# Embedding gathers issued five sequences ahead instead of three, in a six-slot buffer

### What does this kernel compute?

```python
h = _L0_tok_ref(x, emb_2, emb_3, emb_4, proj_w, proj_b)      # three rows table[ids] of 128 per token, concatenated, @ proj_w.T + proj_b
h = h + _L0_attn_ref(_layernorm(h), basis, q_coeffs, k_coeffs, v_coeffs, o_coeffs, decay_logit, out_scale)
h = h + _L0_ffn_ref(_layernorm(h), w_gate, w1, w2, w3, w_sg, w_su, w_sd)

# in _L0_ffn_ref
scores = xf @ w_gate.T
top_vals, top_idx = jax.lax.top_k(scores, TOP_K)             # TOP_K = 6
expert_weights = jax.nn.softmax(top_vals, axis=-1)
x1 = jax.nn.silu(jnp.einsum('td,eid->tei', xf, w1))
x3 = jnp.einsum('td,eid->tei', xf, w3)
y = jnp.einsum('tei,eid->ted', x1 * x3, w2)
routed = jnp.einsum('ted,te->td', y, comb)
shared = jax.nn.silu(xf @ w_sg.T) * (xf @ w_su.T) @ w_sd.T
return (routed + shared).reshape(orig_shape)
```

### What was edited?

One constant is changed. `GATH_RING` sets three things at once: the slots of the buffer `gath` and of its semaphores (four become six), the number of sequences whose embeddings are issued before the first round (`embed(0)` to `embed(2)` become `embed(0)` to `embed(4)`), and the distance in the rounds (`embed(t + 3)` becomes `embed(t + 5)`). An `embed(s)` in a round t waits for TensorE to have read sequence t - 1, before and after. The number of gathers stays the same; the last of them is issued in round 26 instead of 28.

```diff
--- before.py
+++ after.py
@@ -45,7 +45,7 @@
 SLOTS = 8
 XN_RING, RANK_RING, RES_RING, ACC_RING, YG_RING = 4, 2, 2, 4, 8
 X_RING, W_RING, Y_RING = 3, 4, 4
-GATH_RING = 4
+GATH_RING = 6
 LAYOUTS = 2
 BUFS = 3
 ZERO_BLOCKS, ZERO_COLS = 64, 2 * QUAD * P
```

### Where does the old version spend its time?

How to read it: one execution, slowest core, us unless ns; L and a number is a source line. 1 busy time by engine, 2 the same in 40 slices (tenths; PEclk the granted TensorE clock), 3 DMA queues, 4 the chain that set the end, 5 groups by cost and what they waited for, 6 DMA issues and landing times.

```text
span 2481.7 us, 42864 instructions
## 1 busy us (share of the span) xinstructions
PE 1469.6 (59%) x11377; PEld 1165.6 (47%) x11377; DVE 1372.1 (55%) x6253; ACT 704.3 (28%) x1474; POOL 1854.9 (75%) x1940
## 2 busy tenths in 40 slices
PE   4555566777667766677777776556665555554000
PEld 3444455555545555555566565445544444443000
DVE  5567666666666556666656666566653333333222
ACT  1111233343223333333333333223332222222000
POOL 6777777767677777777777777777777777777776
PEclk8777788888778777788888887778887766776555
DMA  6974336656537776666678887747888888887222
GB/s 234 395 262 146 98 113 184 193 171 177 166 96 224 223 215 172 188 181 180 181 222 244 235 229 227 211 122 233 235 250 255 252 244 242 245 248 211 70 73 61
DMA packets 570883, 490.53 MB, mean 198 GB/s; under 512 B 59793, under 2 KB 527506, under 8 KB 570642
## 3 DMA queue, kind: packets, MB, share of 16 engines
q1 hardware_dynamic: 509202, 361.85, 48.1%
q0 software_dynamic: 61440, 125.95, 18.3%
HBM read 298.81 MB, written 188.74 MB: 196 GB/s over the span
## 4 chain that ended last, share of the span: by engine, by line
POOL 35%; PE 20%; DVE 16%; issue 15%; DMA 5%; SPq 5%; DVEq 3%; ACT 1%; POOLq 0%
POOL y_got L508 18%; POOL x_dram L497 11%; POOL gath L484 5%; DMA x_rows<-x_dram 4%; PE ps_u L1045 4%; PE ps_b L948 3%; SPq L406 2%; PE ps_y L1055 2%; PE ps_x L910 2%; PE ps_e L1011 2%; DVE xn L704 2%; SPq L402 1%; PE ps_a L973 1%; DVE spent L858 1%; DVE stats L682 1%
## 5 line engine op out<-in xcount | busy, mean ns | idle before, releaser
L497 POOL DMA_INDIRECT x_dram<-xn,idx x768 | 752.3, 980 | 259.6 <-issue 232.0
L508 POOL DMA_INDIRECT y_got<-y_dram,idx x768 | 728.8, 949 | 234.1 <-issue 232.9
L1045 PE MATMUL ps_u<-x_cols,w_exp 128*64 128x128 f32 x4352 | 393.8, 338 | 146.2 <-DVE hid L879 144.3
L484 POOL DMA_INDIRECT gath<-emb,ids x384 | 367.6, 957 | 118.2 <-issue 115.7
L1045 PEld LDWEIGHTS ps_u<-x_cols,w_exp 128*64 128x64 f32 x4352 | 312.6, 172 | 207.5 <-issue 203.5
L870 DVE SCALAR_TENSOR_TENSOR acc<-y_got,weight,acc 128x128 f32<-128x128 f32 x768 | 270.9, 353 | 227.9 <-DMA y_got<-y_dram,idx 168.4
L910 PE MATMUL ps_x<-ident,x_rows 128*128 128x128 f32 x1088 | 210.5, 326 | 271.0 <-DMA x_rows<-x_dram 270.5
L879 DVE TENSOR_TENSOR hid<-gated,ps_u 128x256 f32<-128x256 f32 x272 | 113.4, 417 | 394.2 <-ACT gated L548 393.8
L910 PEld LDWEIGHTS ps_x<-ident,x_rows 128*128 128x128 f32 x1088 | 151.6, 167 | 339.5 <-DMA x_rows<-x_dram 297.2
L544 ACT ACTIVATE x_cols<-ps_x 128x512 f32<-128x512 f32 x272 | 162.1, 596 | 406.2 <-PE ps_x L910 404.2
L1055 PE MATMUL ps_y<-w_exp,hid 64*128 64x128 f32 x2176 | 242.2, 352 | 0.8 <-ACT y_rows L558 0.8
(11 more groups left out here) (165 smaller groups left out, 2179.3 us busy)
## 6 DMA issues: line engine op xcount, KB each, us to landing
w_exp<-experts SPq DMA_DIRECT2D x1088, 128.0 KB
x_rows<-x_dram SPq DMA_DIRECT2D x272, 256.0 KB
y_dram<-y_rows SPq DMA_DIRECT2D x272, 256.0 KB
x_dram<-y_rows SPq DMA_DIRECT2D x12, 4096.0 KB, 27.9
x_dram<-xn,idx POOLq DMA_INDIRECT x768
y_got<-y_dram,idx POOLq DMA_INDIRECT x768
out<-res SPq DMA_DIRECT2D x32, 256.0 KB
acc<-out SPq DMA_DIRECT2D x32, 256.0 KB, 4.4
```

What stands on the lines that cost most here:

```text
L484: pool.indirect_dma_start(gath[:, s % GATH_RING, n, c, :], None, emb[n], bass.IndirectOffsetOnAxis(ap=ids[:, n, at:at + 1], axis=0)).then_ ...
L497: pool.indirect_dma_start(x_dram[g % BUFS], bass.IndirectOffsetOnAxis(ap=idx[:, s, c, k:k + 1], axis=0), xn2[:, s % XN_RING, c, :], None). ...
L508: pool.indirect_dma_start(y_got[:, r % YG_RING, k, :], None, y_dram[g % BUFS][0:QUADS[g] * QUAD * P, :], bass.IndirectOffsetOnAxis(ap=idx[ ...
L1045: last = pe.matmul(ps_u[above, at], w_exp[:, q % W_RING, j, half * INTER:(half + 1) * INTER], chunk(x_cols[:, q % 2, :], j), start=True, s ...
```

### How fast was the old version?

| | |
|---|---|
| time, median of 3 runs | 2481.24 us (2478.87 to 2483.46) |
| profiled execution, own time | 2483.45 us |
| its span in the profile | 2481.7 us |
| PE busy | 1469.6 us, 59% |
| DVE busy | 1372.1 us, 55% |
| ACT busy | 704.3 us, 28% |
| POOL busy | 1854.9 us, 75%, 1940 instructions |
| mean granted TensorE clock | 0.768 of full speed |

### What did the forecast say?

The prediction took GpSimd's issue stream of 1920 indirect DMAs to bound the kernel. It took all 27.3 us of waits for idx off 2481.2 us, giving 2453.9, and predicted 2454 us, range 2450 to 2470.

### Faster or slower?

New time over old: 0.9923, so faster.

| | before | after |
|---|---|---|
| time, median | 2480.27 us (2478.87 to 2483.46, 4 runs) | 2461.62 us (2456.20 to 2466.89, 4 runs) |
| profiled execution, own time; span | 2483.45; 2481.7 us | 2456.20; 2454.5 us |
| ratio of times | | 0.9923 (0.9897 to 0.9948) |

The changed kernel takes 0.8% less. Its profiled execution is the fastest of the four; they lie 10.7 us apart, those of before 4.6 us.

A forecast was written before the change was run, and what follows sets the result against it.

The forecast's parts named there:

- GpSimd bounds the kernel, though it reads as 75% busy: Whole span: issue of 1920 indirect DMAs sets the time, busy time and gaps together 2460.6 of 2481.7 us.
- Two sequences of embeddings ahead of the first scatters, 30.5 us of work, cover 27.3 us of waits: Before about 700 us: 24 DMAs moved ahead of the first send remove all waits for idx, 27.3 us.
- Behind the starved stretch GpSimd stands a few us later, and gets 30.5 us back when the embeddings end two rounds sooner: From about 700 us: GpSimd some 3 us later than before, then 30.5 us regained once the embeddings end.
- Nothing of it is lost: At the end: the gain is kept whole, as GpSimd alone sets the last 180 us with TensorE idle.
- The strongest way to the other side: Fuller rounds and delayed sends make quads late, GpSimd waits as much as gained, rounds slip 5 us: about 2487; slower 0.03.
- the late squeeze: Follow-up theory, beyond 1550 us: scatters come too close behind their idx, so longer executions show waits of 3 to 10 us.

### Why was the prediction right, and what it missed?

**The main cause.** GpSimd's stream of 1920 indirect DMAs sets the time, and the change took away the time in which that stream stood still. In the kernel before, the scatters of six sequences waited for their indices from VectorE, 27.3 us in all, of which 25.5 us lie beyond the gap of 0.3 us that every DMA has ahead of it; in the changed kernel nothing beyond that gap is left, and the span fell from 2481.7 to 2454.5 us. Over eight profiled executions, of seven kernels, the span less these waits and less the busy time of the DMAs is 607.3 to 608.3 us.

**GpSimd bounds the kernel, though it reads as 75% busy: right.** Each indirect DMA takes 0.95 to 0.98 us and has a gap of 0.3 us behind it, 1.27 us together, which makes 40 in 50 us. The kernel issues that in nearly all of its span. The Trainium skill, Perfetto Trace Analysis, "DMA Instruction — SWDGE (GPSIMD)", says that the profiler's end of such an instruction is the end of writing descriptors and not the end of the transfer. The trace agrees: a gather of embeddings ends after 0.94 us, and where the trace shows a landing it comes 3.2 us (median) after the start. The issue rate is 41 in 50 us between 2300 and 2350 us with the DMA engines 28% busy, and 41 between 1950 and 2000 us at 82%, so it is not set by the moving of data. The Trainium skill, Perfetto Trace Analysis, "Identifying the Most-Contended Engine", takes an engine's occupancy as a fair measure of how near it is to its limit; here the measurement decides otherwise, since with 76% busy GpSimd's waits longer than such a gap came to 7.3 us of 2454.5 (5.7 and 1.6 us, both at the start).

**Two sequences of embeddings ahead of the first scatters, 30.5 us of work, cover 27.3 us of waits: right, and by size.** In the starved rounds, without fetches, GpSimd has 36 DMAs, 46 us, and the rest of the round takes 49 to 52 us, so it loses 3 to 5 us of distance each round. The changed kernel begins with 28.2 us between an index and its scatter, has 34.9 at sequence 5 and 6.6 us left at sequence 12, when the fetches begin. In the kernel before the single waits in this stretch were 3.3 to 5.8 us, a little wider than the 4 to 6 that were read into it. With one sequence more of lead instead of two, 15.3 us of work, 13.0 us of waits (12.1 beyond the gap) stayed and the kernel took 2467.5 us. With the embeddings three sequences ahead as before, and five ahead only from round 14 on, it took 2480.3 us, the time before (ratio 0.9995, 0.9985 to 1.0004): more slots and an earlier end of the embeddings are worth nothing alone, within 4 us. "By size" needs one correction: taking all 27.3 us off counts the gap of 0.3 us in each of six waits as time to be won, which makes the sum 1.8 us too low. The DMAs' own busy time fell by 1.6 us, which was not forecast, so the two nearly cancel; that is luck.

**Behind the starved stretch GpSimd stands a few us later, and gets 30.5 us back when the embeddings end two rounds sooner: right.** The first scatter of sequence 12 started at 686.6 us against 682.3, so 4.3 us later where 3 were forecast, and that of sequence 27 at 1601 against 1628, 27 us earlier.

**Nothing of it is lost: this term was too small, and most likely it is why the point 2454 lay 8 us under the median of 2461.6 us.** The sum took the loss in the late rounds as nil and named it only as what may eat some. It judged the room there by TensorE's busy time, 54 us of a round of 76. That reading was off: by the times at which VectorE writes the indices (1389.5, 1457.3, 1525.7 and 1594.5 us) the experts' part and VectorE took about 68 us for a round of up to 11 blocks of four in the kernel before already, of which TensorE is busy 48, and the 76 us are GpSimd's own round with embeddings. Where the embeddings have ended, a round of fetches and scatters costs GpSimd 61 us; so the distance between an index and its scatter shrinks by 7 us in each such round, and in the changed kernel it comes down to 0.6 us at sequence 30.

It might have been worse. In the kernel before, that distance at sequence 30 was 9.2 us, and GpSimd now comes 27.4 us earlier. What made room is that the index too comes 18.9 us earlier, as in the kernel before VectorE and TensorE had themselves waited for GpSimd in these rounds: VectorE 12.0 us at once for fetched rows, and TensorE 20.5 us at once for a load of experts' rows that itself stood 17.4 us behind the scatters. In the changed kernel these two rounds are shorter by 12.0 and 8.4 us. Their waits between 1400 and 1830 us, VectorE's for fetched rows and TensorE's for the rows of the experts, both of the kernel before, then TensorE's of the changed one, where VectorE's is gone:

```profile
DVE acc L870 <- DMA y_got<-y_dram,idx: 15.8, 2, 12.0
...
PE ps_x L910 <- DMA x_rows<-x_dram: 53.0, 20, 20.5
...
PE ps_x L910 <- DMA x_rows<-x_dram: 43.1, 24, 4.4
```

The fastest execution, 2456.2 us, had no wait in the late rounds and came within 2.3 us of the sum of 2453.9; taken off the 2483.45 us of the execution in whose trace the 27.3 us stand, and not off the median, the sum would have been 2456.2. Another, of 2459.5 us, showed 4.8 us of waits there (4.2 beyond the gap) and no other new one. With one sequence of lead more still, one more late round lost its embeddings, 13.1 us of waits appeared, and the median rose to 2473.2 us. That the executions of 2463 to 2467 us are long for the same reason is likely but not shown, as none of them has a profile. The range of 2450 to 2470 us held all of them.

**The strongest way to the other side, late blocks and late indices costing more than was gained: it did not come.** Its mechanism is the late squeeze, real but a fraction of the gain: none and 4.2 us beyond the gap in the two profiles. GpSimd's waits for stored expert outputs stayed at 0.6 us.

**What was understood wrongly on the way.** Before one of the runs it was expected that the lead must be held until the rounds without fetches end for good, near 1300 us. With five ahead only until round 13 and three from then on, the kernel took 2466.0 us, not 2474 to 2484. VectorE's sums of what GpSimd fetches tie its rounds to GpSimd's: the distance at sequences 17 to 22 was 30 falling to 5.6 us with the lead and without. VectorE's waits for fetched rows between 700 and 1400 us were 7.2 us instead of 30.1. All that this kernel lost was one wait of 9.7 us, where the embeddings were left out. A lighter load in the late rounds wasn't found either: 10 blocks of four instead of 11 shortened such a round by about 1 us and not by 5, filled up the one short round, and gave 2464.0 us, with 9.4 us of late waits.

### What carries over to other kernels?

Where one engine issues everything in program order, work of it that depends on nothing near can be put ahead of the instructions that starve, and it is worth the waits it covers, here 13.4 us for 15.3 us of work moved, and 25.5 us, all there was, for 30.5: count them in the waits of that engine, without the gap that would be there anyway, and compare them with the time of the moved instructions. The work moved ahead is missing behind; look in the trace at the distance between producer and consumer in the rounds that become lighter, since the gain ends where that distance reaches zero, and here one sequence of lead beyond what the wait needed made the kernel 12 us slower. Where the consumer also feeds the producer, as with the fetches here, the distance is set anew by that loop, and a lead won before it is not carried through.

### What did the runs show of the hardware that was not expected?

- The issue of indirect DMAs by GpSimd hardly changes with what else goes on: 366 to 368 us busy for the 384 gathers of embeddings in all eight profiled executions, with issue gaps of 115.7 to 116.6 us. The busy time of all 1920 lies between 1846.1 and 1850.2 us.
- Between the two profiles of the changed kernel it is waits for VectorE that differ, by 4.2 us, while the busy time of the DMAs differs by 1.0 us the other way. In line with that, the two kernels that keep at least 6 us between idx and scatter in the late rounds, and have few waits early, spread over 2.3 and 2.1 us in four executions (2466.47 to 2468.72, 2464.81 to 2466.93), and those that come near zero there over 6.5 to 11 us in four to ten executions (2461.84 to 2468.32, 2457.69 to 2465.00, 2475.32 to 2483.29, 2469.65 to 2478.17, 2456.20 to 2466.89). The kernel before, with six waits early and at least 9 us late, lies between, at 4.6 us. That the late rounds make the spread is argued from this and not shown.
